# A macaron block with two expert mixtures: another order of the first mixture's preparation

## The edit

TensorE, ScalarE and VectorE get another order in the preparation: the 16 tiles' rows and the routing of both octets come ahead, the centring of the weights and the Gram matrices come behind and between them, and a Gram matrix is issued in two halves. The second octet's `place` no longer stands behind `hidden_maxima`, `hidden_scales` and `with_gamma`. The GpSimd scatters no longer wait for turned rows, and the pads no longer wait for the last scatter's issue. The work itself stays the same.

```diff
--- before.py
+++ after.py
@@ -86,7 +86,6 @@
         consts = sb("consts", [P, 4, TB])
         half_, inv_d, eps_, mone = (consts[:, k] for k in range(4))
         nhalf = sb("nhalf", [P, TB])
-        sent = sb("sent", [P, 1])
         before = sb("before", [P, E, E])
         after = sb("after", [P, E, E])
         jrow = sb("jrow", [P, NJ])
@@ -276,9 +275,9 @@
         sc_p = [sem(f"pads_written{b}") for b in range(2)]
         s_out = sem("stored")
 
-        (p_id, p_k, p_sent, p_m, p_ws, p_c, p_mx, p_mt, p_md, p_mb, p_q, p_gam, p_w1g, p_w1h, p_w1l, p_w2h, p_w2l, p_wt, p_wtc,
+        (p_id, p_k, p_m, p_ws, p_c, p_mx, p_mt, p_md, p_mb, p_q, p_gam, p_w1g, p_w1h, p_w1l, p_w2h, p_w2l, p_wt, p_wtc,
          p_g, p_gh, p_gl, p_rt, p_rc, p_rw, p_on) = (sem("p_" + n) for n in (
-            "identity", "constants", "rows_sent", "m", "less_row", "centred", "maxima", "maxima_T", "maxima_diag", "maxima_all", "q",
+            "identity", "constants", "m", "less_row", "centred", "maxima", "maxima_T", "maxima_diag", "maxima_all", "q",
             "gam", "w1g", "w1h", "w1l", "w2h", "w2l", "wt", "wtc", "g", "gh", "gl", "rt", "rc", "rw", "on"))
 
         (r_mv, r_rs, r_nr, r_v2, r_r2, r_hh, r_hl, r_T, r_hT, r_L, r_lgd, r_ex, r_m, r_pre, r_cnt, r_sp, r_pad, r_tab,
@@ -455,8 +454,6 @@
 
             def pads(G):
                 sp.wait_ge(r_pad, G + 1)
-                if G == 0:
-                    sp.wait_ge(p_sent, 1)
                 if G >= 2:
                     sp.wait_ge(b_h2, NJ * (G - 1))
                     sp.wait_ge(b_U, NJ * (G - 1))
@@ -668,10 +665,7 @@
                         quad_again(Q - 1)
                 quad_again(Q0 + GQ - 1)
                 for t in range(GT):
-                    if t < TO:
-                        pool.wait_ge(r_hT, t + TO - 2)
                     scatter(GT * G + t)
-                pool.memset(sent[:, :], 0.0).then_inc(p_sent, 1)
 
             def mixture(f):
                 G, p0 = 2 * f, f * NP
@@ -1155,24 +1149,26 @@
                 quad_norm(3)
                 row_lows(4, 6)
                 quad_factors(3)
+                row_lows(6, 9)
+                logits(0)
+                row_lows(9, 10)
+                choose(0)
+                row_lows(10, 12)
+                place(0)
                 centre(0)
-                row_lows(6, 8)
+                row_lows(12, 14)
                 centre(1)
-                chain(0)
-                row_lows(8, 10)
+                row_lows(14, 16)
+                logits(1)
+                choose(1)
                 centre(2)
-                row_lows(10, 12)
+                place(1)
                 centre(3)
                 hidden_maxima()
-                row_lows(12, 14)
+                tables(0)
                 max_row(1)
-                row_lows(14, 16)
                 hidden_scales()
-                logits(1)
-                choose(1)
                 with_gamma(0)
-                place(1)
-                tables(0)
                 with_gamma(1)
                 gram_low(0)
                 with_gamma(2)
@@ -1544,6 +1540,11 @@
                         row_T(i - 1)
                 row_T(hi - 1)
 
+            def more(lo, hi):
+                for i in range(lo, hi):
+                    row(i)
+                    row_T(i - 1)
+
             def weights():
 
                 def centre(e):
@@ -1575,22 +1576,21 @@
                     act.wait_ge(p_q, 2)
                     act.activation(w2h[k][:, :, :], w2r[:, :, k, :], ACT.Copy, scale=q2).then_inc(p_w2h, 1)
 
-                tokens(0, 6)
+                tokens(0, 8)
+                row(8)
+                exps(0)
+                more(9, 14)
                 centre(0)
-                tokens(6, 8)
+                more(14, 16)
+                row_T(15)
+                w1T_copy(0)
                 centre(1)
-                w1T_copy(0)
-                exps(0)
+                exps(1)
                 w1T_copy(1)
-                tokens(8, 10)
                 centre(2)
-                tokens(10, 12)
+                w1T_copy(2)
                 centre(3)
-                w1T_copy(2)
-                tokens(12, 14)
                 w1T_copy(3)
-                tokens(14, 16)
-                exps(1)
                 act.wait_ge(l_gam, 16)
                 act.wait_ge(p_q, 1)
                 act.activation(gamB[:, :, :], gamB[:, :, :], ACT.Copy, scale=q1).then_inc(p_gam, 1)
@@ -1804,15 +1804,15 @@
                                                 w1r[:, e, c, (2 * b + j) * P:(2 * b + j + 1) * P], identf[:, :])
                     last.then_inc(p_wt, 1)
 
-            def w1_gram(e):
+            def w1_gram(e, c):
                 pe.wait_ge(p_wtc, 2 * e + 2)
                 if e == 1:
                     pe.wait_ge(p_rc, 1)
-                for c in range(KC):
-                    for k in range(HC):
-                        last = pe.matmul(weight_gram(e)[:, c * D:(c + 1) * D], w1T[:, e % 2, k, c * P:(c + 1) * P],
-                                         w1T[:, e % 2, k, :], start=(k == 0), stop=(k == HC - 1))
-                last.then_inc(p_g, 1)
+                for k in range(HC):
+                    last = pe.matmul(weight_gram(e)[:, c * D:(c + 1) * D], w1T[:, e % 2, k, c * P:(c + 1) * P],
+                                     w1T[:, e % 2, k, :], start=(k == 0), stop=(k == HC - 1))
+                if c == KC - 1:
+                    last.then_inc(p_g, 1)
 
             def maxima_T(k):
                 pe.wait_ge(p_mx, k + 1)
@@ -1878,6 +1878,11 @@
                         router(i - 1)
                 router(hi - 1)
 
+            def more(lo, hi):
+                for i in range(lo, hi):
+                    row_T(i)
+                    router(i - 1)
+
             def weights():
                 pe.wait_ge(p_id, 1)
                 pe.wait_ge(l_rw, 48)
@@ -1893,24 +1898,28 @@
                 last.then_inc(p_rt, 1)
 
                 pe.wait_ge(p_rc, 2)
-                tokens(0, 6)
+                tokens(0, 8)
+                row_T(8)
+                more(9, 11)
+                prefix(0)
+                more(11, 14)
                 w1_T(0)
-                tokens(6, 8)
+                more(14, 16)
+                router(15)
+                w1_gram(0, 0)
+                w1_gram(0, 1)
                 w1_T(1)
-                w1_gram(0)
-                prefix(0)
-                tokens(8, 10)
+                prefix(1)
+                w1_gram(1, 0)
+                w1_gram(1, 1)
                 w1_T(2)
-                tokens(10, 12)
-                w1_gram(1)
+                w1_gram(2, 0)
+                w1_gram(2, 1)
                 w1_T(3)
-                tokens(12, 14)
                 maxima_T(1)
                 maxima_all(1)
-                tokens(14, 16)
-                w1_gram(2)
-                prefix(1)
-                w1_gram(3)
+                w1_gram(3, 0)
+                w1_gram(3, 1)
                 maxima_T(2)
                 maxima_all(2)
```

## The program it belongs to

```python
def _layernorm(x, axis=-1, eps=1e-05):
    m = jnp.mean(x, axis=axis, keepdims=True)
    v = jnp.var(x, axis=axis, keepdims=True)
    return (x - m) / jnp.sqrt(v + eps)

# x is (2, 2048, 256) f32; D = 256, E = 4 experts, hidden 512
def _L0_ffn_ref(h, router_w, rn_g, rn_b, w1, ln_g, ln_b, w2, on_g, on_b):
    ...
    h_norm = layer_norm(h, rn_g, rn_b)
    g = jax.nn.softmax(jnp.einsum('bsd,ed->bse', h_norm, router_w), axis=-1)
    top2_w, top2_idx = jax.lax.top_k(g, 2)
    top2_w = top2_w / (jnp.sum(top2_w, axis=-1, keepdims=True) + EPS_GATE)
    hid = jnp.einsum('bsd,edh->bseh', h, w1)
    hid = jax.nn.relu(layer_norm(hid, ln_g, ln_b))
    expert_out = jnp.einsum('bseh,ehd->bsed', hid, w2)
    ...
    out = jnp.sum(top2_out * top2_w[..., None], axis=-2)
    return layer_norm(out, on_g, on_b)
x = L0_attn_x
x = x + 0.5 * _L0_ffn_ref(_layernorm(x, axis=-1), ...)
x = x + _L0_attn_ref(_layernorm(x, axis=-1), ...)      # causal linear attention, 16 heads of 16
x = x + 0.5 * _L0_ffn_ref(_layernorm(x, axis=-1), ...)
return x
```

## The kernel as it stood

| what | before |
|---|---|
| time, median of 3 executions | 1046.4 us (1045.54 to 1049.45) |
| profiled execution, its own time | 1040.36 us |
| span of its profile | 1038.6 us |
| PE (TensorE matmul) busy | 838.6 us, 81% |
| DVE (VectorE) busy | 726.9 us, 70% |
| POOL (GpSimd) busy | 563.0 us, 54% |
| ACT (ScalarE) busy | 503.6 us, 48% |

### One profiled run, no edit

One profiled execution on the slowest core, in us unless ns is written; L12 is line 12 of the kernel. 1 busy time (PEld: TensorE's weight loads), 2 busy tenths in 40 slices (PEclk: granted clock), 3 DMA queues, 4 the chain that ended last, 5 costly groups with the idle time before them and its releaser, 6 DMA issues.

```text
span 1038.6 us, 26790 instructions
## 1 busy us (share of the span) xinstructions
PE 838.6 (81%) x8660; PEld 652.0 (63%) x8660; DVE 726.9 (70%) x2097; ACT 503.6 (48%) x950; POOL 563.0 (54%) x633
## 2 busy tenths in 40 slices
PE   2570499999999997888798888997999999999600
PEld 1460277887888775556456555565878888888500
DVE  5577577579788774479779866765676776778355
ACT  3563157533444554566666755533674333444311
POOL 4256222663456461777777558673235723555374
PEclk9975699999999999999999989998999999999955
DMA  9052573576566521111222122326345656665343
GB/s 321 20 175 106 137 187 99 174 179 181 145 147 165 144 83 40 45 36 47 58 47 61 30 60 64 126 82 162 84 123 173 202 135 172 166 163 143 116 148 111
DMA packets 191290, 126.06 MB, mean 121 GB/s; under 512 B 126389, under 2 KB 180921, under 8 KB 190649
## 3 DMA queue, kind: packets, MB, share of 16 engines
q1 hardware_dynamic: 177890, 89.72, 33.1%
q0 software_dynamic: 12288, 33.57, 10.7%
q10 hardware_dynamic: 984, 1.07, 0.3%
HBM read 50.89 MB, written 47.19 MB: 94 GB/s over the span
## 4 chain that ended last, share of the span: by engine, by line
PE 55%; DVE 13%; POOL 9%; issue 8%; ACT 6%; SPq 4%; DMA 4%; ACTq 0%; DVEq 0%; POOLq 0%
PE banks L1973 5%; PE banks L1958 5%; PE banks L1960 5%; PE banks L1959 5%; PE banks L1974 5%; PE banks L1975 5%; POOL slots_in L635 4%; PE banks L2065 3%; PE banks L1934 3%; POOL area L726 3%; PE banks L1935 3%; PE banks L2067 2%; PE banks L2180 2%; PE banks L2066 2%; SPq L544 2%
## 5 line engine op out<-in xcount | busy, mean ns | idle before, releaser
L643 POOL TENSOR_TENSOR stds<-vare,expo 128x4 f32<-128x4 f32 x76 | 81.1, 1067 | 214.9 <-DVE vare L961 214.3
L1973 PE MATMUL banks<-w2all,area 128*128 x608 | 166.1, 273 | 3.7 <-DVE area L975 3.7
L1958 PE MATMUL banks<-area,w1h 128*128 128x256 f16 x608 | 167.1, 275 | 0.0
L1959 PE MATMUL banks<-area,w1h 128*128 128x256 f16 x608 | 167.0, 275 | 0.0
L1960 PE MATMUL banks<-area,w1l 128*128 128x256 f16 x608 | 166.8, 274 | 0.0
L1974 PE MATMUL banks<-w2all,area 128*128 x608 | 165.7, 273 | 0.0
L1975 PE MATMUL banks<-w2all,area 128*128 x608 | 165.7, 273 | 0.0
L975 DVE SCALAR_TENSOR_TENSOR area<-banks,area 128x512 f16<-128x512 f32 x152 | 104.5, 688 | 65.5 <-ACT area L1514 62.8
L1514 ACT ACTIVATE area<-banks 128x512 f16<-128x512 f32 x152 | 89.9, 591 | 114.0 <-PE banks L1960 113.7
L635 POOL DMA_INDIRECT slots_in<-area,spos x96 | 101.3, 1055 | 52.4 <-issue 25.9
L773 POOL TENSOR_TENSOR area<-area 128x512 f16<-128x512 f32 x64 | 79.6, 1254 | 78.4 <-ACT area L1730 78.2
(11 more groups left out here) (279 smaller groups left out, 2200.1 us busy)
## 6 DMA issues: line engine op xcount, KB each, us to landing
area<-slots_in SPq DMA_DIRECT2D x76, 256.0 KB, 3.1
slots_out<-area SPq DMA_DIRECT2D x152, 128.0 KB, 2.6
X<-in_L_attn_x_dram SPq DMA_DIRECT2D x8, 512.0 KB, 7.9
slots_in<-zrow SPq DMA_DIRECT2D x16, 256.0 KB, 2.2
area<-area SPq DMA_DIRECT2D x256, 16.0 KB
out_dram<-X SPq DMA_DIRECT2D x32, 128.0 KB, 2.5
area<-slots_in SPq DMA_TRANSPOSE x152
area<-in_L_ffn_w_dram SPq DMA_DIRECT2D x4, 512.0 KB, 11.8
```

The source lines that it names most:

```text
L1958: pe.matmul(o, w1h[c][m][:, bass.ds(e, 1), :], a[:, c], start=(c == 0), stop=False)
L1959: pe.matmul(o, w1h[c][m][:, bass.ds(e, 1), :], a[:, KC + c], start=False, stop=False)
L1973: pe.matmul(o, Rh[:, p % 2, k, rows], w2h[k][:, bass.ds(e, 1), :], start=(k == 0), stop=False)
```

## Expected

The prediction took the routing to bound the kernel's start: three pieces give 16.7 us, but the weights on VectorE then bound it, leaving about 14 us: 1046.4 - 14 gives 1032 us, 8 times in 10 between 1027 and 1040 us.

## Timing with the edit

Run time went down by 1.4%.

| | before | after |
|---|---|---|
| time, median of 4 executions | 1046.88 us (1045.54 to 1049.45) | 1031.42 us (1030.99 to 1032.04) |
| ratio after to before | | 0.9861, 95% interval 0.9827 to 0.9894 |
| profiled execution, its span | 1038.6 us | 1029.4 us |
| PE, DVE, ACT, POOL busy | 838.6, 726.9, 503.6, 563.0 us | 837.8, 728.3, 501.2, 563.3 us |

The kernel became 1.4% faster, and the busy times stayed. The two spans differ by 9.2 us only, because the profiled execution of before was a short one: 1040.36 us, where its timed executions begin at 1045.54 us.

The account below looks back on a forecast made before the run.

Parts of the forecast that it names:

- three pieces: On the routing's chain to the first block's load: idle GpSimd, earlier first octet and pads' issue, together 16.7 us.
- 7.22 us of idle GpSimd between the octets: GpSimd's wait between the octets' scatters goes, as the second octet is placed while the first is scattered: 7.22 us.
- about 4 us by which the first octet is placed sooner: In the preparation, with no centring ahead of it, the first octet is placed some 4 us sooner, an estimate.
- 5.5 us of pads: Pads' issue leaves the 8.8 us between last scatter and first load; about 3 us stay: 5.5 us gained.
- TensorE is nearly idle where the change acts: In the preparation TensorE was taken to be nearly idle, with the routing bounding the kernel; no size given.
- The cap: Weights on VectorE, with 12.88 us to spare, end near 97 us as the new bound: gain about 14 us.
- The rival that did not come: GpSimd's 32 scatters all stretch to 2.12 us beside busy VectorE, ending 20 us later: about 1061 us; slower 0.05.

## Looking back

### Why the prediction was right

**The main cause.** The kernel took 1031.42 us where 1046.4 - 14 = 1032 us had been forecast, and the range of 1027 to 1040 us held it. It is faster because the first block's load is issued at 88.76 us instead of 105.78 us, so that the blocks start as soon as VectorE has ended the weights; before, VectorE stood idle for 12.88 us at that point. Layer one's first matmul starts 14.6 us sooner, and the time fell by about as much: 15.5 us between the two medians, and by the ratio 14.6 us, with an interval from 11.1 to 18.1 us. That the forecast is met to 0.6 us is closer than such an interval can vouch for, and part of it is luck, as the next paragraphs show.

**The pieces of the routing.** The prediction put three pieces on the chain to the first load: 7.22 us of idle GpSimd between the octets, about 4 us by which the first octet is placed sooner, and 5.5 us of pads, together 16.7 us. The trace after has 6.9, 5.9 and 5.7 us, less 1.5 us by which the 32 scatters themselves became longer (a mean of 1170 ns against 1123 ns): 17.0 us. The 4 us were mis-sized by 1.9 us, the longer scatters were left out of the sum, and the two nearly cancel.

Behind the mis-sized term stands a reading that did not hold, that TensorE is nearly idle where the change acts. In the trace of before it is busy for 17.64 of the 23 us from 52 to 75 us, and what matters more, its list had the sums that give each row its slot (`prefix`, which `place` needs) behind a Gram matrix. TensorE and VectorE before, then VectorE after:

```profile
38.03 4.79 PE L1813 MATMUL banks<-area 128*128 128x256 f32 x16
43.13 0.20 DVE L881 COPY pre<-banks 128x36 f32<-128x36 f32 x1 [3.74 <-PE banks L1869]
```

```profile
37.84 0.20 DVE L875 COPY pre<-banks 128x36 f32<-128x36 f32 x1 [0.58 <-PE banks L1869]
```

VectorE waited 3.74 us for the first octet's sums, and waits 0.58 us after the change: 3.2 us of wait that went from the path of the first scatter, beside the centring that the 4 us were put down to. In the second octet's 7.22 us, too, the sums stood behind a Gram matrix: they could have begun at 71.21 us, when their input was written, and began at 72.86 us.

**The cap.** It was forecast that the weights on VectorE would take over as the bound and end near 97 us. They end at 98.66 us, against 98.46 us before: their work was only moved about the routing. Of the 1.7 us beyond the forecast 1.6 us go with a first Gram matrix on TensorE that ran slower in this trace than in that of the kernel with the pads put back behind the scatters, where the weights end at 97.02 us (last section). So the first block starts 12.8 us sooner (98.58 us against 111.35 us) and not 14 us. But layer one's first matmul gains 14.6 us. The step that was missed is the second block: before, VectorE waited another 2.33 us for its load after the first block, and by now that load has landed when VectorE comes to it, so the second block starts 14.9 us sooner (100.57 us against 115.45 us). These two misses had opposite signs, and the total of 14 us owes something to that.

**The parts by themselves.** These runs tell which part did what:

| kernel | first load issued | layer one's first matmul | ratio to before |
|---|---|---|---|
| before | 105.78 us | 120.00 us | 1 |
| pads' wait dropped, old order | 100.79 us | 114.70 us | 0.9962 (0.9937 to 0.9987) |
| new order, pads still behind the last scatter | 94.08 us | 108.26 us | 0.9895 (0.9868 to 0.9923) |
| both, the change | 88.76 us | 105.38 us | 0.9861 (0.9827 to 0.9894) |
| the change, second layer's maximum over one expert only | 88.22 us | 102.22 us | 0.9823 (0.9785 to 0.9861) |

The starts are of one trace each; in a second trace of before the first matmul started at 120.68 us, 0.7 us later than in the first. The order is the larger part: alone it gains 11.7 us at the first matmul, the pads alone 5.3 us, and both 14.6 us instead of 17.0 us. The missing 2.4 us are the cap, of which up to 1.6 us are the slower Gram matrix of that one trace. The last row shows what the cap is: with 3.3 us of the weights' reductions taken from VectorE and the first load in its place, the first matmul came 3.2 us sooner. In each row the first matmul's gain is the time's gain to within a microsecond or so (for the pads alone 5.3 us against 4.0 us, for the last row 17.8 us against 18.5 us), so what is won in the preparation is kept to the end. Two single executions need not show it: the traced one after ends only 9.2 us ahead of the traced one before, as it lost 4.0 us in the one place late in the first mixture where its granted clock fell to 0.50 for 6.8 us, and an unchanged kernel lost 5.0 us in the same way.

**The rival that did not come.** The strongest way to a slower kernel was that every scatter, beside a busy VectorE, stretches to the 2.12 us of one of them. It did not come, and VectorE was no busier beside the scatters than before: for 35.7 of the 46.9 us from the first to the last of them, against 42.0 of 52.3 us. Ten of the 32 scatters stretch after the change, two of them to 2.12 us, and eight before. What holds a scatter up in these traces is not a busy VectorE but one kind of its instructions. GpSimd and VectorE after the change, in order of time:

```profile
61.91 0.96 POOL L632 DMA_INDIRECT slots_in<-area,spos  x1 [0.30 <-issue]
62.06 0.17 DVE L1081 TENSOR_SCALAR nmean<-rsum 128x2 f32<-128x2 f32 x1
62.14 4.59 DVE L1086 TENSOR_REDUCE mxw<-area 128x1 f32<-128x1024 f32 x4
63.17 0.96 POOL L632 DMA_INDIRECT slots_in<-area,spos  x1 [0.30 <-issue]
64.43 0.96 POOL L632 DMA_INDIRECT slots_in<-area,spos  x1 [0.30 <-issue]
65.70 0.96 POOL L632 DMA_INDIRECT slots_in<-area,spos  x1 [0.30 <-issue]
...
83.23 2.12 POOL L632 DMA_INDIRECT slots_in<-area,spos  x1 [0.30 <-issue]
83.31 1.20 DVE L1109 TENSOR_TENSOR area<-area 128x1024 f32<-128x1024 f32 x1
```

Beside four reductions that fill VectorE for 4.59 us the scatters keep their 0.96 us. Beside a TENSOR_TENSOR of 1.20 us, the multiplication of the weights by gamma, whose two operands both lie in SBUF, a scatter takes 1.2 us more. The other stretched ones, too, start beside an instruction with two operands in SBUF, of 0.42 to 1.23 us, and nine of the ten end 0.83 or 0.84 us after that instruction has ended. The Trainium skill, page "GPSIMD Engine Reference", section "1. Specifications", says that GpSimd's interface to SBUF is shared with VectorE, with contention from instructions in a 2-port mode or with two SBUF inputs. By that rule the reductions, with one input, leave the scatters alone and the instructions on two SBUF tensors hold them up, and the trace agrees: 0.96 us beside the former, 2.12 us beside the latter. The long ones of this kind are few in the preparation, eight of 1.2 us with the weights, and the most that a scatter lost beside one was 1.16 us. All 32 together became 1.5 us longer, and the rival's 20 us had no source.

### What to carry to other kernels

Where two chains lead to the start of a pipeline, the idle time of their common consumer (here 12.88 us on VectorE) bounds what shortening the later chain can bring to the first block, here 12.8 us, so read it first and take the smaller of the two. Look at the second and third block too: a chain that is issued in steps of 4 us can go on being late after the first block is on time, and here the second block's own wait of 2.33 us went as well, so that layer one's first matmul gained 14.6 us. Look at what stands ahead of a short step in each engine's list, also where the engine seems to have time: a Gram matrix of 4.79 us ahead of the sums cost VectorE 3.74 us. A wait that only orders writes to places that don't overlap, as pads and scatters here, is worth its whole length while the chain behind it is the bound (5.3 us at layer one's first matmul in the old order), and here about half of that once another chain is near (2.9 us in the new one, from one trace of each kernel).

### What the runs showed of the hardware that was not expected

A scatter's issue on GpSimd is held up by single VectorE instructions with two operands in SBUF. What counts is which of the two starts first, or nearly so: beside one that runs as the scatter starts, or begins 0.08 us behind it, the scatter ends 0.83 or 0.84 us after that instruction, in nine of ten cases after the change. Beside one that begins 0.9 us into the scatter it keeps its 0.96 us, and so did three in the trace of before whose instruction began within 0.02 us of them. VectorE full with reductions for 4.59 us left it at 0.96 us. The rival of the slower scatters was priced as if a busy VectorE were enough.

The first Gram matrix's 16 matmuls took 6.73 us after the change and 5.21 us in the kernel with the pads behind the scatters, from the same start to within 0.2 us, though the granted clock of their stretches reads 1.00 in both, the higher of the two levels; the single matmuls took 634 ns against 380 ns in the median. The second and third Gram matrices took 3.72 us in both. The kernel with the pads behind the scatters took 5.41 us for the fourth, against 3.72 us after the change, and there the clock does tell: it reads 0.50 from 70.3 to 73.7 us. What slowed the first one stays open.

In that kernel the weights on VectorE ended 1.6 us sooner, at 97.02 us, and the rows show how this follows from the first Gram matrix. After the change it stands ahead of the second octet's sums on TensorE, and VectorE waits for these:

```profile
50.32 6.73 PE L1812 MATMUL banks<-area 128*128 128x256 f32 x16 [0.65 <-ACT area L1561]
58.16 0.20 DVE L875 COPY pre<-banks 128x36 f32<-128x36 f32 x1 [1.74 <-PE banks L1869]
```

With the Gram matrix of 5.21 us that wait was 0.22 us, and every later step of the weights comes 1.6 us sooner: the slots are written at 57.84 instead of 59.47 us, the scales end at 97.02 instead of 98.66 us. With these sums ahead of the first Gram matrix VectorE would have up to 1.7 us of wait less on the path that now bounds the first block, an estimate from this wait; it was not tried.
